# The second group's router in a fused vision block: sigmoid and logits in other places of the order

## The edit

VectorE's `router_hidden` is cut in two for both groups. The first group calls both halves one after the other, as before. For the second group the sum and the reciprocal (`router_sigmoid`) go between the arc shift and the image means' scaling (`take_mean(0)`), and the two products (`router_weighed`) between `shift_scores(1)` and `row_low(0)`. ScalarE's exponential moves ahead of `exp_arc(1)`. TensorE's `router_logits(1)` moves from behind `mlp_up(0)` to behind the third transpose, ahead of the last mixer product and of all of the MLP.

```diff
@@ ScalarE
             wp_high(2)
+            router_hidden(1)
             exp_arc(1)
             take_row(0)
             exps(1)
-            router_hidden(1)
             take_v(1)
@@ TensorE
             transpose_y(2)
+            router_logits(1)
             mixer(1, 1, [4], [1])
             for i in range(MF):
                 mlp_up(i)
-                if i == 0:
-                    router_logits(1)
@@ VectorE
-            def router_hidden(g):
+            def router_sigmoid(g):
                 js = images_of(g)
                 dve.wait_ge(s["rexp_ready"], g + 1)
                 v.tensor_scalar(rden[:, js], ps_rexp(g), 1.0, None, ALU.add).then_inc(s["rden_ready"], 1)
                 dve.wait_ge(s["rden_ready"], g + 1)
                 v.reciprocal(rrec[:, js], rden[:, js]).then_inc(s["rrec_ready"], 1)
+            def router_weighed(g):
+                js, nb = images_of(g), G_IMAGES[g]
                 dve.wait_ge(s["rrec_ready"], g + 1)
                 v.scalar_tensor_tensor(ps_hid(g), ps_hid(g), 1.0 / S, rrec[:, js],
                                        ALU.mult, ALU.mult).then_inc(s["rhid_ready"], 1)
...
             arc_shift(1)
+            router_sigmoid(1)
             take_mean(0)
             max_scores(1)
             shift_scores(1)
+            router_weighed(1)
             row_low(0)
...
             for t in TILES_OF[0]:
                 f_low(t)
-            router_hidden(1)
             probs_factors(1)
```

More of the change, by code:

```diff
@@ L1368, in router_hidden @@
                 dve.wait_ge(s["b_in"], 16)
-                nb = G_IMAGES[g]
                 v.tensor_tensor(weighed[:, :, js], ps_hid(g).unsqueeze(1).to_broadcast([P, 3, nb]),
@@ L1618, in _ @@
             h0_add(4)
-            router_hidden(0)
+            router_sigmoid(0)
+            router_weighed(0)
             h0_stats(4)
```

## The computation

```python
xn = _rms(x, w_norm_in)
route_in = xn.mean(axis=1)
logits = jax.nn.silu(route_in @ router_w1) @ router_w2 + router_b2
probs = jax.nn.softmax(logits, axis=-1)
p_medium, p_full = (probs[:, 1], probs[:, 2])
...
mixed = ssm_out + (p_medium + p_full)[:, None, None] * slr_out
mixed = mixed.at[:, -1:, :].add(p_full[:, None, None] * arc_ctx)
out = jnp.concatenate([mixed, xn], axis=-1) @ mix_w
out = residual + _rms(out, w_norm_out)
summary = out.mean(axis=1, keepdims=True) @ bus_compress
```

## Where the time went without the edit

| | |
|---|---|
| median of 3 runs | 83.81 us (83.66 to 84.43) |
| the profiled execution's own time | 84.33 us |
| its span in the profile | 82.6 us |
| TensorE matmul busy | 76.5 us, 93% of the span |
| VectorE busy | 64.2 us, 78% |
| ScalarE busy | 50.2 us, 61% |
| GpSimd busy | 45.3 us, 55% |
| the chain that ended last | TensorE 64%, VectorE 20%, ScalarE 5%, issue 5%, GpSimd 3% |

### Its profile

One profiled execution on the slowest core, in us unless ns is written; L12 is line 12 of the kernel. 1 busy time (PEld: TensorE's weight loads), 2 busy tenths in 40 slices (PEclk: granted clock), 3 DMA queues, 4 the chain that ended last, 5 costly groups with the idle time before them and its releaser, 6 DMA issues.

```text
span 82.6 us, 1917 instructions
## 1 busy us (share of the span) xinstructions
PE 76.5 (93%) x648; PEld 64.0 (77%) x648; DVE 64.2 (78%) x210; ACT 50.2 (61%) x134; POOL 45.3 (55%) x94
## 2 busy tenths in 40 slices
PE   4999999999999999999999999999999999999700
PEld 2269988997678777876666888899899899999600
DVE  0264999966989976939868987769859999998990
ACT  1648841769888666997146959799378429930000
POOL 7567996550030499539998079792984203750000
PEclk9999999999999999999999999999999999999996
DMA  1999995898000000020000000000000020200111
GB/s 19 314 298 377 405 438 248 258 429 337 0 0 0 12 8 0 0 67 22 8 0 0 0 0 0 0 0 8 0 0 4 0 60 8 60 0 6 53 54 54
DMA packets 3126, 7.32 MB, mean 89 GB/s; under 512 B 513, under 2 KB 1581, under 8 KB 2861
## 3 DMA queue, kind: packets, MB, share of 16 engines
q1 hardware_dynamic: 2709, 6.96, 23.4%
q10 hardware_dynamic: 408, 0.24, 1.0%
HBM read 6.43 MB, written 0.59 MB: 85 GB/s over the span
## 4 chain that ended last, share of the span: by engine, by line
PE 64%; DVE 20%; ACT 5%; issue 5%; POOL 3%; DVEq 0%; POOLq 0%
PE bank L1024 8%; DVE xhat L1546 8%; PE bank L899 5%; PE bank L874 5%; PE bank L866 4%; PE bank L852 4%; PE bank L880 4%; PE bank L1107 4%; PE bank L1113 3%; PE bank L1108 3%; PE bank L905 3%; DVE xhat L1542 2%; DVE xhat L1577 2%; DVE square L1523 2%; PE bank L931 2%
## 5 line engine op out<-in xcount | busy, mean ns | idle before, releaser
L534 POOL TENSOR_TENSOR pw_lo<-square,pw_hi 128x360 fp32r<-128x360 f32 (+1 forms) x10 | 8.1, 823 | 8.3 <-DVE square L1523 8.2
L843 PE MATMUL bank<-wp_lo,pw_hi 128*120 128x256 f32 (+1 forms) x40 | 11.5, 288 | 0.0
L844 PE MATMUL bank<-wp_hi,pw_lo 128*120 128x256 f32 (+1 forms) x40 | 11.2, 280 | 0.0
L845 PE MATMUL bank<-wp_hi,pw_hi 128*120 128x256 f32 (+1 forms) x40 | 11.2, 279 | 0.0
L1107 PE MATMUL bank<-f_hi,wf_lo 128*128 128x360 f32 (+1 forms) x32 | 9.8, 321 | 0.1
L485 POOL TENSOR_TENSOR rs<-ve,minus_half 120x2 f32<-120x2 f32 (+1 forms) x5 | 3.8, 752 | 11.0 <-DVE ve L1289 10.9
L1108 PE MATMUL bank<-f_hi,wf_hi 128*128 128x360 f32 (+1 forms) x32 | 9.2, 299 | 0.0
L730 ACT ACTIVATE relu<-bank 128x360 f32<-128x360 f32 (+1 forms) x16 | 6.5, 407 | 2.1 <-PE bank L1113 2.1
L735 ACT ACTIVATE pw_hi<-relu 128x360 fp32r<-128x360 f32 (+1 forms) x16 | 7.1, 445 | 0.5
L843 PEld LDWEIGHTS bank<-wp_lo,pw_hi 128*120 128x120 f32 (+1 forms) x40 | 7.1, 178 | 0.2 <-POOL pw_lo L534 0.2
L844 PEld LDWEIGHTS bank<-wp_hi,pw_lo 128*120 128x120 f32 (+1 forms) x40 | 7.1, 178 | 0.0
(11 more groups left out here) (188 smaller groups left out, 215.7 us busy)
## 6 DMA issues: line engine op xcount, KB each, us to landing
patches_and_w<-patches_w_dram SPq DMA_DIRECT2D x5, 308.0 KB, 5.0
patches_and_w<-w_fc_dram SPq DMA_DIRECT2D x1, 1024.0 KB, 4.8
patches_and_w<-w_proj_dram SPq DMA_DIRECT2D x1, 1024.0 KB, 6.9
pack_c<-pack_c_dram SPq DMA_DIRECT2D x1, 832.0 KB, 8.5
patches_and_w<-patches_dram SPq DMA_DIRECT2D x2, 324.0 KB, 6.3
pack_b<-pack_b_dram SPq DMA_DIRECT2D x1, 513.5 KB, 7.1
pack_a<-pack_a_dram SPq DMA_DIRECT2D x1, 384.0 KB, 6.5
out_dram<-a SPq DMA_DIRECT2D x3, 120.0 KB
```

The lines of the kernel that those rows point to most:

```text
L534: g_.tensor_tensor(hid_lo[:, m, group_span(g)], square[:, i % NBUF, 0:G_TOKENS[g]], hid_hi[:, m, group_span(g)].bitcast(F32), ALU.subtract ...
L843: mm(out, left[0], right[1], start=start, stop=False)
L844: mm(out, left[1], right[0], start=False, stop=False)
L845: return mm(out, left[0], right[0], start=False, stop=stop)
```

## Timing with the edit

Faster: a run takes 0.78% less time than it did.

The kernel with the change took 83.50 us in the median of 20 executions, the kernel before 84.16 us in 20 beside it: ratio 0.9922, 95% interval 0.9902 to 0.9942. It is 0.66 us faster (0.49 to 0.82 us by the interval). The forecast was 83.45 us, range 82.9 to 83.9.

What follows compares the result with a forecast made beforehand. TensorE was taken to bound the kernel from the first up-projection to the second group's column transposes. Taking 0.41 us out, less 0 to 0.2 us of delays, gains about 0.3 us: forecast 83.45 us, range 82.9 to 83.9.

Steps and rivals of the forecast that it cites:

- TensorE's stream of up-projections: TensorE bounds the kernel without a wait from the first up-projection to the second group's column transposes at 57.69 us.
- The sum: Over TensorE's stretch from the first up-projection: 0.41 us less 0 to 0.2 us, a gain of about 0.3 us.
- the cost inside the stream: Behind the first up-projection, its last matmul ends at 46.46 and the logits at 46.87: 0.41 us leave the chain.
- The subtraction: Delays at new places, 0 to 0.2 us: first up-projection up to 0.1 us later, image means up to 0.1 us.
- the estimated 0.2 to 0.3 us: Logits' cost on TensorE ahead of the last mixer product, where it otherwise waits some 0.2 us for f_high.
- VectorE's two idle stretches: 0.34 us ahead of the image means, 0.54 us ahead of row's low part; halves of 0.35 to 0.4 us about fill them.
- VectorE's gain lies off the path: Second group's probabilities, gates and first squares start earlier by four VectorE operations, 0.7 us; this itself was counted as no gain.
- later stages move along: Stages behind the up-projections follow TensorE, since gates, the mixer's end and squares start earlier by as much.
- The way to the other side: Both halves overrun their idle stretches and logits delay the first up-projection, by 0.6 us in all: time 84.0 us.

## Looking back

### Why the prediction was right, and which term was too small

**The main cause, TensorE's stream of up-projections, was called rightly.** It was said that TensorE bounds the kernel from the first up-projection on, and that the router's logits, standing behind the first up-projection and waiting for VectorE's products, cost it 0.41 us there. The kernel fell from 84.16 to 83.50 us (ratio 0.9922, 0.9902 to 0.9942), and the cause is that TensorE no longer waits for the logits' input, nor does the logits, inside that stream: by the third up-projection it is 0.50 us earlier. Counted from VectorE's arc maximum, the first up-projection starts at 5.64 us in both traces, the second at 7.15 before and 6.74 after, the third at 8.44 and 7.94, and the last result at 40.48 and 39.96. With only VectorE's products and ScalarE's exponential early and the logits left in their old place, the step between the first two up-projections was 1.24 us (1.51 before, 1.10 with the change). So the 0.41 us were 0.27 us of wait and 0.14 us of logits. That run gained 0.26 us at the end by its trace, no more than this wait: VectorE's earlier probabilities and gates added nothing of their own that the trace shows (its time, ratio 0.996, 0.9929 to 0.999, is too wide to tell). With the logits done four times in the new place the first up-projection came 0.46 us later and the end 0.54 us later: from there on TensorE's delays reach the end.

**The sum was too small in two terms.** The prediction took the cost inside the stream as 0.41 us and subtracted 0 to 0.2 us for delays at the new places, which left 0.3 us. The cost was 0.50 us: the matmul behind the logits needs 0.25 us to its successor, where an unbroken stream needs 0.16, and these 0.09 us had been overlooked. The subtraction was zero. The logits took 0.15 us in the new place, not the estimated 0.2 to 0.3 us, and the load of the first up-projection's weights waited 0.50 us for ScalarE's f_high before and still 0.29 us with the change. VectorE's two idle stretches held both halves, and the image means and the row's low part started no later.

**That the time itself came out at 83.50 us beside the forecast 83.45 us is in part luck.** The forecast was made from 83.81 us, the median of three executions; twenty gave 84.16 us, 0.35 us more. The gain was 0.66 us where the sum had about 0.3 us and the stated time implied 0.36 us. A start that was too low and a gain that was too small nearly cancel.

**The step that held only in part is that VectorE's gain lies off the path.** Four operations, some 0.7 us, leave the way of the second group's probabilities and gates, and the prediction let them count for nothing in themselves. In the kernel before that was so, by little: TensorE's context product had some 0.08 us of room behind ScalarE's copy of the probabilities (an estimate from two gaps, 0.23 us there and 0.15 us where it waits). With TensorE 0.5 us earlier it is not so: with the change and four operations put back ahead of the probabilities, the kernel took 84.02 us (ratio 0.998, 0.9945 to 1.0015), and its trace ends 0.39 us later than that of the change. VectorE's shifted logits came late, ScalarE's exponential waited 0.87 us for them, as in the kernel before, the relu and the copy behind it came late too, and TensorE stood in front of the context. With a similar load of 0.85 us behind the gates (83.95 us, ratio 0.9978, 0.9956 to 1.0) that wait was gone, but the gated context came late instead, the mixer's end waited, and the trace ended 0.25 us later. So the change needs both: TensorE's shorter stream makes the 0.52 us, and VectorE's shorter way keeps them from turning into another wait. The prediction's remark that later stages move along because gates and squares start earlier named this condition, but not how little room there was without it.

**The way to the other side did not come.** In it both halves overrun their idle stretches and the logits delay the first up-projection, by 0.6 us in all. None of it happened with all three parts together. With the logits moved and VectorE left as it was, TensorE stood 1.81 us in front of them and the kernel was slower by a ratio of 1.0143.

The timed gain, 0.66 us, is somewhat above the 0.52 us read from one trace of each kernel. Its interval of 0.49 to 0.82 us holds these, so the 0.14 us between them need no further cause; whether they have one stays open.

### What to carry to other kernels

A small product inside a stream of matmuls cost its wait (0.27 us here), its own time (0.14 us) and the restart behind it (0.09 us); put it where TensorE waits anyway, and bring what it reads there first, since the place alone made this kernel slower (ratio 1.0143). When the engine that bounds is made earlier, ask of each of its later waits how much room it had: work that was off the path by less than the gain (here 0.08 us against 0.50 us) is on it afterwards. An operation added to put a load back should be costed beside what the other engines do at that moment.

### What the runs showed of the hardware

Two tiny VectorE operations of 128 x 6 elements, put behind the second group's gates, took 0.98 us each while GpSimd was at work on its subtractions, and ended when GpSimd's operations did (50.86 and 50.84 us, 52.11 and 52.08 us). The same two put ahead of the probabilities, while GpSimd stood idle, took 0.16 and 0.17 us. They were a tensor_scalar with input and output in SBUF and a scalar_tensor_tensor with two inputs in SBUF; a reciprocal with one input between them took 0.19 us. The Trainium skill, page "SBUF — State Buffer", section "Who interferes with whom", says that VectorE's two-port modes, and VectorE instructions with two SBUF inputs beside a GpSimd one that reads SBUF, contend with GpSimd for a shared port pair, and that the later one is blocked until the other is done. The rows agree in that each operation lasted until GpSimd's was done; whether the tensor_scalar ran in a two-port mode no trace here shows.

In the profiled execution with the logits alone moved, TensorE stood almost idle and then ran at about half of its clock. The windows of that run (stretch, its length, busy time and instructions of each engine, granted clock, DMA share, GB/s):

```profile
44.50:46.30 1.80, 0.04 (x1) 0.00 (x0) 1.47 (x8) 1.80 (x5) 0.47 (x1) 1.00 0.00 0
46.30:47.30 1.00, 0.94 (x6) 0.91 (x7) 0.90 (x4) 0.20 (x1) 0.00 (x0) 1.00 0.00 0
47.30:50.60 3.30, 3.30 (x13) 2.90 (x11) 1.36 (x6) 1.05 (x4) 1.93 (x2) 0.52 0.00 0
50.60:54.00 3.40, 3.40 (x31) 3.02 (x32) 1.91 (x8) 2.88 (x8) 2.49 (x3) 0.96 0.00 0
```

After 1.80 us with 0.04 us of matmuls the clock stayed at 1.00 for another 1.0 us, then fell to 0.52, the lower of its two levels (1.2 GHz), for 3.3 us in which TensorE was busy throughout. In the run with the stretched operations TensorE waited 1.65 us, and the granted clock read 1.00 in the windows behind it. Nor did executions of one kernel agree: the mean granted clock of the four with the logits alone moved was 0.994 twice, 0.979 and 0.973; of the six with the stretched operations it was 0.986 to 0.994 in three and 0.973 to 0.980 in three. Which waits bring the fall was not tried.
